# A decoder layer on eight cores: scan, projections and experts rearranged among the engines

## The edit

- Scan: step 0 no longer goes by transposing and `inject(0)`. TensorE broadcasts B of step 0 (`p_b0`), and VectorE multiplies it with `du` (L1035 on in the new kernel) into the bank that is scanned. The odd steps' states up to step 5 are summed on GpSimd too, so each takes one product on TensorE.
- GpSimd also makes `kx` (two products of 256 columns instead of four activations on ScalarE), ahead of its weighing; `kt` moves from VectorE to ScalarE.
- Front: the convolution's products stand ahead of z's; the four tap diagonals stand ahead of `xnt`; 26 blocks of idle products ahead of X, not 20. ScalarE takes tanh of z behind the two tanh of u, and copies z (`hz`) behind the softplus; GpSimd's `sz` needs it.
- Products that prepare the attentions (biases, `wvt`, `wqkt`, `wvo`) and the products of the cross attention's constant scores move behind the scan. The constant scores take one partition row per quarter, so that rows 0, 32, 64 and 96 are used.
- Experts: the gate's bias is added by VectorE from a copy spread over the partitions; GpSimd computes the sum of gate times b2 (`bsum`) and VectorE adds it to `acc` ahead of expert 5. The transpose of the gate and the two bias products leave TensorE.

The diff, cut to the parts that are spoken of above:

```diff
-    WARM = {"x": 20, "rs": 2, "xu": 2, "u": 10, "split": 8, "gated": 6, "x1": 4,
-            "x1t": 6, "q": 4, "probs": 4, "ov": 14, "ot": 3, "x2": 2, "x2r": 10, "xs": 6, "fprobs": 8, "fpt": 8,
+    WARM = {"x": 26, "rs": 2, "xu": 2, "u": 10, "y": 4, "gated": 6,
+            "q": 4, "ov": 14, "ot": 3, "x2": 2, "x2r": 10, "xs": 6, "fprobs": 8, "fpt": 8,
             "x4t": 7}
     EPS = 1e-5
...
@@ -356,13 +364,11 @@
                 nc.gpsimd.tensor_scalar(diag_tap[:, k, :], ident[:, :], col("conv_w", TAPS + k), 0.5, ALU.mult,
                                         ALU.mult).then_inc(tap_pool, 1)
 
-            diagonal(0)
-            diagonal(1)
+            for k in range(TAPS):
+                diagonal(k)
             pool.wait_ge(xct_ready, 1)
             pool.wait_ge(rsb_ready, 1)
             nc.gpsimd.tensor_tensor(xnt[:, :], xct[:, :], rsb[:, :], ALU.mult).then_inc(xnt_ready, 1)
-            diagonal(2)
-            diagonal(3)
             for h in range(NH):
                 last = nc.gpsimd.tensor_scalar(diagD[:, h, :], ident[:, :], col("D", h), 1.0, ALU.mult, ALU.mult)
             last.then_inc(skip_ready, 1)
@@ -394,19 +400,44 @@
                 part = by_half(p)
                 nc.gpsimd.tensor_tensor(part, part, Cs[:, p // 2].unsqueeze(1).to_broadcast([P, NH, K * T]),
                                         ALU.mult).then_inc(weighted_pool, 1)
-                if p < STEPS - 2:
-                    pool.wait_ge(weighted_pool, p // 2 + 1)
-                    nc.gpsimd.tensor_tensor(hs[:, p, :, 0], hs[:, p, :, 0], hs[:, p, :, 1],
-                                            ALU.add).then_inc(summed_pool, 1)
-
-            for p in range(0, STEPS, 2):
+
+            pool.wait_ge(derived, HEAD)
+            pool.wait_ge(k_ready, 1)
+            for b in range(B):
+                last = nc.gpsimd.tensor_tensor(kx[:, b], kt[:, b].unsqueeze(1).to_broadcast([P, HQ, S]),
+                                               head[:, :].unsqueeze(2).to_broadcast([P, HQ, S]), ALU.mult)
+            last.then_inc(kx_ready, 1)
+
+            def sum_states(p):
+
+                nc.gpsimd.tensor_tensor(hs[:, p, :, 0], hs[:, p, :, 0], hs[:, p, :, 1],
+                                        ALU.add).then_inc(summed_pool, 1)
+
+            for p in range(0, STEPS - 2, 2):
                 weigh_even(p)
+                pool.wait_ge(weighted_pool, p // 2 + 1)
+                sum_states(p)
+                pool.wait_ge(weighted_dve, p // 2 + 1)
+                sum_states(p + 1)
+            weigh_even(STEPS - 2)
 
             pool.wait_ge(x1_ready, 1)
             pool.wait_ge(xbias_ready, 1)
             nc.gpsimd.tensor_tensor(x1b[:, :], x1[:, :], xbias[:, :], ALU.add).then_inc(x1b_ready, 1)
             pool.wait_ge(normed_3, 1)
             nc.gpsimd.tensor_tensor(x23[:, :], x2[:, :], xn3[:, :], ALU.add).then_inc(x23_ready, 1)
+            pool.wait_ge(b2_in, 16)
+            pool.wait_ge(gate_ready, 1)
+            for i in range(2):
+                es = slice(i * E // 2, (i + 1) * E // 2)
+                nc.gpsimd.tensor_tensor(bterm[:, es, :], b2b[:, es, :],
+                                        gate[:, es].unsqueeze(2).to_broadcast([P, E // 2, D]),
+                                        ALU.mult).then_inc(bias_step, 1)
+            for i, n in enumerate((4, 2, 1)):
+                pool.wait_ge(bias_step, i + 2)
+                dst = bterm[:, 0:n, :] if n > 1 else bsum[:, :].unsqueeze(1)
+                nc.gpsimd.tensor_tensor(dst, bterm[:, 0:n, :], bterm[:, n:2 * n, :],
+                                        ALU.add).then_inc(bias_step if n > 1 else bsum_ready, 1)
 
...
@@ -428,15 +459,14 @@
             act.wait_ge(vec_in, 16)
             nc.scalar.activation(expA[:, :], col("log_A", 0, NH * N), ACT.Exp).then_inc(a_ready, 1)
 
-            act.wait_ge(z_ps, 1)
-            pz = p_z[:, 0:NH * T].rearrange("p (h t) -> p h t", h=NH)
-            nc.scalar.activation(tz[:, :, :], pz, ACT.Tanh, scale=0.5).then_inc(tanh_z, 1)
-            nc.scalar.activation(hz[:, :, :], pz, ACT.Copy, scale=0.5).then_inc(z_ready, 1)
-
             act.wait_ge(conv_ps, 1)
             nc.scalar.activation(tu[:, 1, :], p_conv[:, 0:T], ACT.Tanh).then_inc(tanh_u, 1)
             act.wait_ge(taps, TAPS)
             nc.scalar.activation(tu[:, 0, :], cu[:, 0].rearrange("p b s -> p (b s)"), ACT.Tanh).then_inc(tanh_u, 1)
+
+            act.wait_ge(z_ps, 1)
+            pz = p_z[:, 0:NH * T].rearrange("p (h t) -> p h t", h=NH)
+            nc.scalar.activation(tz[:, :, :], pz, ACT.Tanh, scale=0.5).then_inc(tanh_z, 1)
 
             nc.scalar.preload_act_table_set("natural_log_exp_and_others")
             for h in range(NH):
@@ -462,7 +492,12 @@
                 act.wait_ge(c_ps, p // 2 + 1)
                 nc.scalar.activation(Cs[:, p // 2], c_bank(p), ACT.Copy).then_inc(cs_ready, 1)
 
-            act.wait_ge(a_negated, 1)
+            nc.scalar.activation(hz[:, :, :], pz, ACT.Copy, scale=0.5).then_inc(z_ready, 1)
+            act.wait_ge(k_ps, 1)
+            nc.scalar.activation(kt[:, :, :], p_k[:, 0:T].rearrange("p (b s) -> p b s", b=B), ACT.Identity,
+                                 bias=col("x_bk")).then_inc(k_ready, 1)
+
+            act.wait_ge(derived, NEG_A)
             act.wait_ge(delta, 1)
             decays(0)
             decays(1)
...
@@ -579,16 +606,9 @@
             for h in range(NH):
                 nc.tensor.matmul(p_xu[h][:, 0:T], w_u[:, h * P:(h + 1) * P], xct[:, :], start=True,
                                  stop=True).then_inc(xu_ps, 1)
-            keep_warm("xu", bank[7])
-            pe.wait_ge(w_z_in, 16)
-            pe.wait_ge(xnt_ready, 1)
-            for h in range(NH):
-                last = nc.tensor.matmul(p_z[:, h * T:(h + 1) * T], w_z[:, h * P:(h + 1) * P], xnt[:, :],
-                                        start=True, stop=True)
-            last.then_inc(z_ps, 1)
-
             pe.wait_ge(tap_pool, 1)
             nc.tensor.matmul(p_conv[:, 0:T], diag_b[:, :], one[:, :].to_broadcast([P, T]), start=True, stop=False)
+            keep_warm("xu", bank[7])
             pe.wait_ge(xu_ready, 1)
             for k in range(TAPS):
                 pe.wait_ge(tap_pool, k + 2)
@@ -596,6 +616,13 @@
                                         xu[:, 1, :, k:k + S], start=False, stop=(k == TAPS - 1))
             last.then_inc(conv_ps, 1)
 
+            pe.wait_ge(w_z_in, 16)
+            pe.wait_ge(xnt_ready, 1)
+            for h in range(NH):
+                last = nc.tensor.matmul(p_z[:, h * T:(h + 1) * T], w_z[:, h * P:(h + 1) * P], xnt[:, :],
+                                        start=True, stop=True)
+            last.then_inc(z_ps, 1)
+
             pe.wait_ge(dt_in, 16)
             for h in range(NH):
                 last = nc.tensor.matmul(p_dtw[:, h:h + 1], dtw[0:1, h * P:(h + 1) * P], one[0:1, :], start=True,
...
+            pe.wait_ge(bt_ready, 1)
+            for k in range(K):
+                for h in range(NH):
+                    last = nc.tensor.matmul(p_b0[:, k * T:(k + 1) * T], w_x[:, h, k:k + 1].to_broadcast([P, P]),
+                                            u[:, h, :], start=(h == 0), stop=(h == NH - 1))
+            last.then_inc(b0_ps, 1)
+
             pe.wait_ge(cross_in, 32)
             nc.tensor.matmul(p_k[:, 0:T], xwk, CT[:, :, :], start=True, stop=True).then_inc(k_ps, 1)
-            pe.wait_ge(dtc_ready, 2)
             for b in range(B):
                 for half in range(2):
                     last = nc.tensor.matmul(p_v[half * S:(half + 1) * S, b * D:(b + 1) * D], CT[:, b], xwv,
                                             start=True, stop=True)
             last.then_inc(v_ps, 1)
 
-            pe.wait_ge(sz_ready, 1)
-            pe.wait_ge(norm_scaled, 1)
-            for h in range(NH):
-                nc.tensor.matmul(p_gates, sz[:, h, :], w_mean[:, h, :, :], start=(h == 0), stop=False,
-                                 skip_group_check=True)
-            nc.tensor.matmul(p_gates[:, D:], ident[:, :], X[:, :], start=False, stop=True, skip_group_check=True)
+            pe.wait_ge(dt_clamped, NH)
+            pe.wait_ge(du_ready, 1)
+            for h in range(NH):
+                last = nc.tensor.transpose(p_dut[:, h * P:(h + 1) * P], du[:, h, :], ident[:, :])
+            last.then_inc(dut_ps, 1)
+
+            def feed_gates():
+
+                pe.wait_ge(sz_ready, 1)
+                pe.wait_ge(norm_scaled, 1)
+                for h in range(NH):
+                    nc.tensor.matmul(p_gates, sz[:, h, :], w_mean[:, h, :, :], start=False, stop=False,
+                                     skip_group_check=True)
+                nc.tensor.matmul(p_gates[:, D:], ident[:, :], X[:, :], start=False, stop=True, skip_group_check=True)
+
             pe.wait_ge(skip_ready, 1)
+            pe.wait_ge(k_ready, 1)
             for h in range(NH):
```

(163 more changed lines are left out.)

118 lines of the change are left out of this document (54 added, 64 removed).

## The program it belongs to

```python
def _L0_attn_ref(x, ...):                      # mamba layer, D_MODEL 128, D_INNER 256, D_STATE 16, D_CONV 4
    xz = x @ in_proj_w.T
    xp, z = jnp.split(xz, 2, axis=-1)
    xc = causal_depthwise_conv(xp, conv_w) + conv_b
    xc = _silu(xc)
    ssm = xc @ x_proj_w.T
    Bp, Cp, delta_raw = ssm[..., :16], ssm[..., 16:32], ssm[..., 32:]
    delta = jax.nn.softplus(delta_raw @ dt_proj_w.T + dt_proj_b)
    delta = jnp.clip(delta, DT_MIN, DT_MAX)
    A = -jnp.exp(log_A)
    u = xc
    def step(state, inp):
        u_t, d_t, B_t, C_t = inp
        dA = jnp.exp(d_t[:, :, None] * A[None])
        dB = d_t[:, :, None] * B_t[:, None, :]
        state = dA * state + dB * u_t[:, :, None]
        y_t = jnp.einsum('bn,bdn->bd', C_t, state)
        return (state, y_t)
    ...
    y = y + u * D_param
    y = layernorm(y) * norm_w + norm_b
    y = y * _silu(z)
    return y @ out_proj_w.T

def _L0_xattn_ref(query, key, value, ...):     # cross attention, 16 heads of 8, block-causal mask of 32
    ...
def _L0_ffn_ref(x, ...):                       # self attention, then 8 experts, all of them for every token
    ...
    gates = jax.nn.softmax(x @ Wg + bg, axis=-1)
    hmid = jax.nn.relu(jnp.einsum('bsh,ehd->bsed', x, W1) + b1)
    eout = jnp.einsum('bsed,edh->bseh', hmid, W2) + b2
    y = jnp.einsum('bse,bseh->bsh', gates, eout)
    return x + y

x = x + _L0_attn_ref(_layernorm(x), ...)
x = x + _L0_xattn_ref(_layernorm(x), ctx_1024, ctx_1024, ...)
x = x + _L0_ffn_ref(_layernorm(x), ...)
```

## Where the time went without the edit

| what | value |
|---|---|
| time before, median of 2 runs | 71.51 us (71.28 to 71.74) |
| the profiled execution's own time | 71.4 us |
| its span, slowest core (core 5) | 69.7 us |
| spans of the eight cores | 68.6 to 69.7 us |
| mean granted TensorE clock | 1.000, on core 5 0.976 |
| busy, TensorE / VectorE / ScalarE / GpSimd | 64.2 / 41.1 / 31.2 / 20.9 us |

### Its profile

One profiled execution on the slowest core, in us unless ns is written; L12 is line 12 of the kernel. 1 busy time (PEld: TensorE's weight loads), 2 busy tenths in 40 slices (PEclk: granted clock), 3 DMA queues, 4 the chain that ended last, 5 costly groups with the idle time before them and its releaser, 6 DMA issues.

```text
span 69.7 us, 1310 instructions; the slowest of 8 cores (68.6 to 69.7 us)
## 1 busy us (share of the span) xinstructions
PE 64.2 (92%) x447; PEld 50.5 (72%) x447; DVE 41.1 (59%) x126; ACT 31.2 (45%) x99; POOL 20.9 (30%) x46
## 2 busy tenths in 40 slices
PE   4999999879699999999899999999999999999940
PEld 1497787677488887755266787488479989999930
DVE  4637869379999999208718463423447336555570
ACT  2493774654992959513342601333025524444400
POOL 5678998962956647000200000002000000000000
PEclk9999999999999999999999998569999999999999
DMA  0878989999999200000000000000000000000001
GB/s 0 147 131 206 214 195 274 289 357 341 290 290 280 59 0 5 0 5 0 0 0 9 0 0 0 0 0 0 0 0 9 0 0 0 0 0 0 0 0 38
DMA packets 3402, 5.47 MB, mean 79 GB/s; under 512 B 314, under 2 KB 1092, under 8 KB 3396
## 3 DMA queue, kind: packets, MB, share of 16 engines
q1 hardware_dynamic: 3252, 5.35, 29.2%
q10 hardware_dynamic: 144, 0.05, 0.3%
HBM read 5.33 MB, written 0.07 MB: 77 GB/s over the span
## 4 chain that ended last, share of the span: by engine, by line
PE 85%; DVE 5%; POOL 3%; issue 2%; ACT 1%; DVEq 0%; POOLq 0%
PE bank L892 11%; PE bank L559 11%; PE bank L884 9%; PE bank L657 8%; PE bank L664 8%; PE bank L787 3%; POOL hs L395 2%; PE bank L804 2%; PE bank L716 2%; DVE acc L1130 2%; PE bank L634 2%; PE bank L795 1%; PE bank L595 1%; PE bank L580 1%; POOL hs L399 1%
## 5 line engine op out<-in xcount | busy, mean ns | idle before, releaser
L892 PE MATMUL bank<-x4t,w 128*128 128x128 f32 x64 | 12.4, 280 | 0.0
L884 PE MATMUL bank<-w,hid 128*128 128x128 f32 x64 | 11.9, 276 | 0.0
L559 PE MATMUL bank<-idle 128*128 128x512 bf16 (+2 forms) x32 | 10.7, 420 | 1.0 <-POOL idle L325 1.0
L535 ACT ACTIVATE hid<-bank,cv 128x128 f32<-128x128 f32 x16 | 5.9, 368 | 11.1 <-PE bank L892 11.0
L1139 DVE TENSOR_SCALAR hid<-bank,cv 128x128 f32<-128x128 f32 x16 | 5.6, 351 | 7.3 <-PE bank L892 7.2
L892 PEld LDWEIGHTS bank<-x4t,w 128*128 128x128 f32 x64 | 9.5, 192 | 0.5 <-DVE x4t L1122 0.4
L884 PEld LDWEIGHTS bank<-w,hid 128*128 128x128 f32 x64 | 9.5, 192 | 0.0
L1032 DVE TENSOR_TENSOR_SCAN hs<-dA,bank 128x512 f32<-128x512 f32 x8 | 9.3, 1205 | 0.3 <-PE bank L657 0.3
L454 ACT ACTIVATE dA<-bank,negA 128x126 f32<-128x126 f32 x32 | 8.7, 406 | 1.5 <-DVE bank L1020 1.5
L657 PE MATMUL bank<-diag_bn,du_t 128*128 128x256 f32 x32 | 8.2, 385 | 0.6 <-DVE du_t L1023 0.6
L657 PEld LDWEIGHTS bank<-diag_bn,du_t 128*128 128x128 f32 x32 | 5.8, 190 | 1.5 <-issue 0.8
(11 more groups left out here) (245 smaller groups left out, 111.4 us busy)
## 6 DMA issues: line engine op xcount, KB each, us to landing
w<-in_W_dram SPq DMA_DIRECT2D x1, 2048.0 KB, 12.2
ws<-in_w_self_dram SPq DMA_DIRECT2D x1, 260.0 KB
wm<-in_w_mamba_dram SPq DMA_DIRECT2D x2, 128.0 KB, 3.2
wc<-in_w_cross_dram SPq DMA_DIRECT2D x1, 256.0 KB, 3.9
wm<-in_w_mamba_dram SPq DMA_DIRECT2D x1, 161.0 KB, 3.4
X<-in_x_dram SPq DMA_DIRECT2D x1, 64.0 KB, 2.0
CT<-in_ctx_t_dram SPq DMA_DIRECT2D x1, 64.0 KB, 4.6
out_dram<-acc SPq DMA_DIRECT2D x1, 64.0 KB, 1.6
```

Of the source, the lines that this page charges most:

```text
L535: nc.scalar.activation(hid[:, f % 8, :], p_hid[f % 4][:, 0:T], ACT.Relu, bias=col("b1", f)).then_inc(hid_even, 1)
L559: nc.tensor.matmul(dst[:, 0:n * P], idle[:, :].to_broadcast([P, P]), idle[:, :].to_broadcast([P, n * P]), start=True, stop=True)
L884: nc.tensor.matmul(p_exp[e % 3][:, 0:D], hid[:, f % 8, :], w2[:, f, :], start=(f % FT == 0), stop=(f % FT == FT - 1)).then_inc(exp_ps, 1)
L892: nc.tensor.matmul(p_hid[f % 4][:, 0:T], w1[:, f // FT, (f % FT) * P:(f % FT + 1) * P], x4t[:, :], start=True, stop=True).then_inc(hid_ps, 1)
```

## A guess before measuring

TensorE bounds the scan before, GpSimd after; TensorE paces the experts. 71.5 - 1.2 (scan) + 0.1 (behind it) - 0.8 + 0.4 (experts) = 70.0, with a little for TensorE's clock 70.1 us; range 68.9 to 71.3 us.

## On the chip

New time over old: 0.9644, so faster.

The changed kernel takes 68.57 us (median of 11 runs, 68.37 to 69.26), the kernel before 71.49 us in the same sessions (10 runs). The ratio is 0.9644 (95% interval 0.9587 to 0.9702): faster by 2.5 us if the ratio is taken, 2.9 us if the medians are. The forecast was 70.1 us with 68.9 at the low end.

What follows compares the result with a forecast made beforehand.

Steps and rivals of the forecast that it cites:

- That TensorE held y before, and GpSimd would hold it after: Scan until y: TensorE, busy without a gap from 20 to 31 us, sets the end before; GpSimd's later-starting chain does after.
- The size of the scan's gain: Scan's end: y at 30.1 us instead of 31.35, 1.2 us earlier.
- GpSimd's chain: Scan on GpSimd: sz done 13.15, diagonals 17.6, kx 19.0, three rounds about 8.8 us, last weighing 1.28, ending 29.1.
- The split of the scan's parts: Scan on TensorE: inject(0), three state products of 0.43 us and most preparing products leave, counted together, no separate gains.
- Front: no net gain: Ahead of the scan: longer idle products delay X's product some 0.3 us; the convolution ahead of z gives about that back.
- Behind the scan: 0.1 us of loss expected: After y: the moved products fit into gaps, except perhaps 0.1 us.
- both terms: Experts: TensorE loses two bias products and a transpose, 0.8 us; the bias sum ahead of expert 5 gives 0.4 back.
- The strongest rival, a lower TensorE clock around the end of the scan: TensorE's waits lower its clock, later products take twice as long, GpSimd's rounds 0.3 us longer: 72.5 us; no own chance.

## Afterwards

### Why the prediction was right in direction and short by almost half

In this section u is the end of the convolution (its second half is written by VectorE), y the scan's output, and x4t the experts' input; stretches between them are medians over the eight cores.

**The main cause.** The kernel is faster by 2.5 us (ratio 0.9644) because products that prepare the later attentions (biases, weight products, constant and bias scores) no longer stand on TensorE between the scan's state products and y. They and one product that stayed took 2.85 us there, one behind the other, and y waited for them; what left is 2.52 us. With this deferral alone in the kernel before, the ratio was 0.9663 (0.9588 to 0.9738), and the stretch from u to y shrank from 22.92 to 20.62 us. The second part is the experts: 0.80 us from x4t to the last add, on all eight cores; with the deferral alone this stretch stayed at 16.98 us, as before.

**That TensorE held y before, and GpSimd would hold it after: right.** The chain of waits of the changed kernel (core 5; start us, us, what):

```profile
11.81 0.87 POOL tz L385
...
12.76 0.73 POOL sz L387
13.49 2.01 POOL diag_bn L392 x4
...
15.73 1.76 POOL diag_bn L392 x3
17.48 1.14 POOL kx L407 x2
18.63 1.23 POOL hs L401
...
26.77 1.24 POOL hs L401
...
28.05 1.15 PE bank L698 x4
```

This is the chain that was forecast, link by link. It begins with the copy of z that now stands behind the softplus on ScalarE. Putting that copy back early shortened u to y by another 1.3 us (to 19.63) and brought the ratio to 0.9463. So the late copy is a cost inside a change that is faster as a whole.

**The size of the scan's gain: the step that failed.** The forecast had y 1.2 us earlier; it came 2.06 us earlier on core 5, and the median from u to y fell by 1.99 us. The term that was mis-sized is GpSimd's chain. The two products for silu of z ended 0.3 us later than forecast (13.49, not 13.15). The seven diagonals of B took 3.99 us start to start, not the 4.46 of before (VectorE's conversions no longer run beside them; with the copy of z early they do again, and the diagonals took 4.22 us, but the overlap alone was not tried). kx took 1.1 us, not 1.4. Three rounds of a weighing and two sums took 8.15 us (18.58 to 26.73), not 8.8: the forecast had put a wait behind every operation, and only the one between a weighing and its sum is there. The first weighing so started at 18.58, not 19.0, and the last one ended at 27.99, not 29.1. From there to y it took 1.3 us, not 1.0. In all y came 0.8 us earlier than forecast.

**The split of the scan's parts: never priced, and it matters.** The prediction counted the removal of step 0's injection, of three state products and of the preparing products as one relief of TensorE. Run apart, the deferral of the preparing products alone gives 2.3 us, and the rest of the rebuild takes 0.3 us back; with the copy of z put back early, that rest gives 1.0 us instead. Moving only the odd steps' sums from GpSimd back to TensorE changed u to y from 20.93 to 20.85 us: a wash, because TensorE then ran without a hole behind the same late first sum.

**Front: no net gain, right.** u comes at 8.31 to 8.94 us, before at 8.43 to 9.21. The longer idle products delayed X's product by 0.64 us on core 5 (3.71, before 3.07), twice the 0.3 us of the forecast, and the centred X by 0.42 us (copied at 4.75, before at 4.33), but u came at 8.42 there and at 8.43 before. With 20 blocks of idle products in the changed kernel instead of 26, u spread from 7.93 to 9.61 us over the cores in one execution, and the times could not be told apart (68.50 and 68.57 us).

**Behind the scan: 0.1 us of loss expected, 0.18 us measured** (y to x4t, 18.26 to 18.44 us). With the deferral alone it is 18.45 us, so this is the price of the moved products.

**Experts: mechanism right, both terms off.** TensorE lost the gate's bias product, the transpose and the bias product (0.31 + 0.11 + 0.41 = 0.83 us), and 0.29 us more, by which tiles behind them had been slower (one of 0.42 us is now 0.22, a pair of 0.64 is 0.55): VectorE's last hidden tile starts 14.33 us after x4t, before 15.45 us, on core 5. The forecast left out these 0.29 us; what makes those tiles faster was not tried. The bias sum in front of the last three adds costs 0.31 us (63.54 to 63.85), not 0.4. Net -0.80 us, not -0.4.

**The strongest rival, a lower TensorE clock around the end of the scan, did not come about.** Although TensorE waited 1.16 us up to 20.71 and was busy only 3.48 of the last 4.30 us before y, the granted clock was 1.00 there, and GpSimd's rounds took 2.7 us each, no longer than forecast. It fell to 0.50 where it also fell before, in the self attention, on cores 4 and 5 (windows, core 5: us, TensorE busy (count), its weight loads, VectorE, ScalarE, GpSimd, granted clock, DMA share, GB/s):

```profile
25.00:29.30 4.30, 3.48 (x18) 2.15 (x16) 3.12 (x5) 1.06 (x4) 2.92 (x4) 1.00 0.38 123
...
42.00:43.00 1.00, 1.00 (x3) 0.45 (x4) 0.43 (x2) 0.52 (x3) 0.00 (x0) 0.53 0.00 0
43.00:44.00 1.00, 1.00 (x6) 0.94 (x5) 0.00 (x0) 0.20 (x2) 0.00 (x0) 0.50 0.00 0
```

0.50 is the lower of its two levels, 1.2 GHz. Just ahead of the fall, from 41 to 42 us, TensorE was busy 0.88 us on core 5; on core 6 it was busy 0.90 us there and the clock stayed at 1.00, so what decides is not shown. The cores with the fall need 19.65 us from y to x4t instead of 18.44. Since the slowest core is what counts, an execution with one such core is longer: those of the changed kernel took 69.06 to 69.26 us, the others 68.37 to 68.57. The kernel before has the same fall (core 5, 19.31 against 18.26 us), in seven of eleven later executions, and the cores at full clock show the gain of the other stretches too, so the fall is not what makes the gain.

### What to carry to other kernels

Ahead of a join such as y here, list what stands in program order on the critical engine between the last product that the join needs and the join itself; work for later stages that is put there "into a gap" is paid for once the gap is gone (here 2.3 of its 2.5 us). When an engine is relieved, follow the next chain back to its first link, not only to the engine: here a 0.4 us copy on ScalarE, moved behind the softplus, set the start of all of GpSimd's work and cost 1.3 us net. Test the parts of a large change one by one, as a faster whole can hold parts that cost.

### What the runs showed of the hardware that was not expected

VectorE's small operations between tiles in SBUF took up to three times as long in the run in which GpSimd worked beside them. The same four instructions, core 0: first the changed kernel, where GpSimd waits for z until 12.38 us, then with the copy of z early, where it makes the diagonals from 10.60 to 14.86 us.

```profile
11.36 0.28 DVE L1023 TENSOR_TENSOR rem<-bank,bc 32x128 f32<-32x128 f32 x1
11.68 0.22 DVE L1025 CAST bc<-rem 32x128 bf16<-32x128 f32 x1
11.93 0.28 DVE L1027 TENSOR_TENSOR bc<-rem,bc 32x128 bf16<-32x128 f32 x1
12.25 0.42 DVE L1029 SCALAR_TENSOR_TENSOR du<-de,u 128x256 f32<-128x256 f32 x1
```

```profile
10.85 0.28 DVE L1023 TENSOR_TENSOR rem<-bank,bc 32x128 f32<-32x128 f32 x1
11.17 0.69 DVE L1025 CAST bc<-rem 32x128 bf16<-32x128 f32 x1
11.89 0.60 DVE L1027 TENSOR_TENSOR bc<-rem,bc 32x128 bf16<-32x128 f32 x1
12.53 0.72 DVE L1029 SCALAR_TENSOR_TENSOR du<-de,u 128x256 f32<-128x256 f32 x1
```

The first, with one input in PSUM, takes 0.28 us in both; the cast goes from 0.22 to 0.69, the subtraction from 0.28 to 0.60, du from 0.42 to 0.72 us. So the late copy of z had a benefit too: VectorE's first scan starts 5.85 us after u with it and 6.47 us without it (core 0). No run changed only this overlap. The Trainium skill, "SBUF — State Buffer", section "Who interferes with whom", says that VectorE shares a pair of SBUF ports with GpSimd and needs it for an operation with two SBUF inputs and for a cast in a two-port mode, not for one with a single SBUF input outside such a mode. The rows agree: 0.28 us in both for the one that reads PSUM, 0.60 instead of 0.28 for the one with two SBUF inputs. In which mode the cast ran, no row shows.
